# A transformer layer on 8 cores: the projection stage reads x with tokens along columns

### Which function is being tuned?

```python
# B, T, DM = 2, 4096, 2048; 16 query heads, 4 key/value heads, head size 128
n = layernorm(x)                       # (x - mean) / sqrt(var + 1e-5), per token
q, k, v = n @ wq, n @ wk, n @ wv       # the projection stage: DM x 2048, DM x 512, DM x 512
x = x + attention(q, k, v) @ wo        # online softmax over chunks of 512 keys
f = layernorm(x)
x = x + qlinear(silu(qlinear(f, w_gate)) * qlinear(f, w_up), w_down)
# qlinear: ternary weights, scale = mean(abs(w)); activations rounded to 8 bits
```

### Which lines change?

The host also hands over x transposed (DM x tokens). A block is 4 slices of DM for the 512 tokens of a chunk, 1 MB, loaded into one of two buffers. POOL subtracts the mean and DVE multiplies by the reciprocal deviation, both in place over 128x2048 f32; ACT and DVE split it into bf16 halves. The per-token mean and factor are brought along columns by two 128x128 f32 transposes per 128 tokens; ACT copies the mean to SBUF. Rows of x are still loaded, in halves of 512 KB through two half buffers, for the statistics alone. Sums of absolute values in this stage go by halves (two per group), and the buffers of stored results go from three to two.

```diff
+                if len(abs_src) < 192:
+                    abs_src.append(d[rows, c * 2048:c * 2048 + 1024])
+                    abs_src.append(d[rows, c * 2048 + 1024:(c + 1) * 2048])
+                else:
+                    abs_src.append(d[rows, c * 2048:(c + 1) * 2048])
...
-    ABS_P = 96
+    ABS_P = 192
...
-    quads_in = [[] for _ in range(NG)]
     tiles_in = [[] for _ in range(NG)]
+    blocks_in = [[] for _ in range(NG)]
     for ci in range(1, NCI):
         n = first_group[ci] - first_group[ci - 1]
-        for x in range(16):
-            s = first_group[ci - 1] + x * (n - 1) // 16
-            quads_in[s].append(16 * ci + x)
-            if x % 4 == 0:
-                tiles_in[s].append(4 * ci + x // 4)
+        for t in range(4):
+            tiles_in[first_group[ci - 1] + t * n // 16].append(4 * ci + t)
+            blocks_in[first_group[ci - 1] + (3 + t) * n // 8].append(4 * ci + t)
...
-        x_sb = sb(st, "x_sb", [128, 2 * DM], F32)
+        x_sb = sb(st, "x_sb", [128, DM], F32)
+        xt = sb(st, "xt", [128, 2 * 2048], F32)
...
-        ab = sb(st, "ab", [128, 2 * 2048], F32)
+        og = [sb(st, f"og{x}", [128, 2 * 512], BF16) for x in "hl"]
+        ab = sb(st, "ab", [128, 2 * 1024], F32)
+        mean_b = sb(st, "mean_b", [128, 512], F32)
...
-        tb = [ps(st, f"tb{i}", [128, 512], F32) for i in range(4)]
+        bn2 = sb(st, "bn2", [128, 2 * 40], F32)
+        std = sb(st, "std", [128, 40], F32)
+        rst = sb(st, "rst", [128, 40], F32)
         pb = [ps(st, f"pb{i}", [128, 512], F32) for i in range(4)]
+        mb = [ps(st, f"mb{i}", [128, 512], F32) for i in range(2)]
+        rb = [ps(st, f"rb{i}", [128, 512], F32) for i in range(2)]
...
             def load_x(j):
-                if j >= 2:
-                    SY.wait_ge(x_free, j - 1)
-                SY.dma_start(out=x_sb[:, (j % 2) * DM:(j % 2 + 1) * DM],
-                             in_=tile_rows(j)).then_inc(x_in[j % 2], 16)
+                for e in (2 * j, 2 * j + 1):
+                    if e >= 2:
+                        SY.wait_ge(x_free, e - 1)
+                    SY.dma_start(out=x_sb[:, (e % 2) * 1024:(e % 2 + 1) * 1024],
+                                 in_=tile_rows(j)[:, (e % 2) * 1024:(e % 2 + 1) * 1024]
+                                 ).then_inc(x_in[e % 2], 16)
+
+            def load_t(n):
+                ci, q = divmod(n, 4)
+                src = d_xqT if ci < 2 else d_xkvT
+                c = (ci if ci < 2 else ci - 2) * 512
+                if n >= 2:
+                    SY.wait_ge(y_lo, n - 1)
+                SY.dma_start(out=xt[:, (n % 2) * 2048:(n % 2 + 1) * 2048].rearrange(
+                                 "p (k c) -> p k c", k=4),
+                             in_=src[q * 512:(q + 1) * 512, c:c + 512].rearrange(
+                                 "(k p) c -> p k c", p=128)).then_inc(t_in[n % 2], 16)
...
             load_x(0)
-            load_x(1)
             SY.dma_start(out=identf_s[:, :], in_=d_identf).then_inc(s_cst, 16)
             SY.dma_start(out=ident_s[:, :], in_=d_ident).then_inc(s_cst, 16)
+            load_t(0)
+            load_x(1)
+            load_x(2)
             load_w(0)
-            load_x(2)
             load_x(3)
+            load_t(1)
+            for j in tiles_in[0]:
+                load_x(j)
+            load_w(1)
+            load_t(2)
+            load_t(3)
             for g in range(NG):
-                if g == 0:
-                    for j in tiles_in[0]:
-                        load_x(j)
-                    for i in items_for(1):
-                        load_w(i)
-                else:
+                if g >= 1:
                     store(g - 1)
                 if g + 1 < NG:
                     for j in tiles_in[g + 1]:
                         load_x(j)
+                    for n in blocks_in[g + 1]:
+                        load_t(n)
...
-            def turn(q):
-                j, qd = divmod(q, 4)
-                TE.wait_ge(ln_y, j + 1)
-                if q >= 4:
-                    TE.wait_ge(t_lo, q - 3)
-                for k in range(4):
-                    c = (j % 2) * DM + (qd * 4 + k) * 128
-                    t = TE.transpose(tb[q % 4][:, k * 128:(k + 1) * 128], x_sb[:, c:c + 128],
-                                     identf_s[:, :])
-                t.then_inc(t_done, 1)
-                if qd == 3:
-                    TE.wait_ge(t_done, q + 1)
-                    TE.nop().then_inc(x_free, 1)
+            def spread(j):
+                ci, t = divmod(j, 4)
+                TE.wait_ge(ln_rst, j + 1)
+                if t == 0 and ci >= 2:
+                    TE.wait_ge(m_copied, ci - 1)
+                    TE.wait_ge(y_mul, 4 * (ci - 1))
+                c = slice(t * 128, (t + 1) * 128)
+                TE.transpose(mb[ci % 2][:, c], bn2[:, 2 * j:2 * j + 1].to_broadcast([128, 128]),
+                             identf_s[:, :])
+                TE.transpose(rb[ci % 2][:, c], rst[:, j:j + 1].to_broadcast([128, 128]),
+                             identf_s[:, :]).then_inc(m_turned, 1)
 
             TE.wait_ge(s_cst, 32)
-            for q in range(16):
-                turn(q)
+            for j in range(4):
+                spread(j)
...
+                    if gi == 0 and k % 4 == 0:
+                        TE.wait_ge(y_lo, 4 * ci + k // 4 + 1)
...
-                for q in quads_in[g]:
-                    turn(q)
-
-        def quad_dst(q, x):
-            j, qd = divmod(q, 4)
-            ci, t = divmod(j, 4)
-            v = lnt[x][ci % 2][:, qd * 2048:(qd + 1) * 2048]
-            return v.rearrange("p (k c) -> p k c", k=4)[:, :, t * 128:(t + 1) * 128]
-
-        def quad_src(q):
-            return tb[q % 4][:, :].rearrange("p (k c) -> p k c", k=4)
+                for j in tiles_in[g]:
+                    spread(j)
...
+            def mean_copy(ci):
+                SE.wait_ge(m_turned, 4 * (ci + 1))
+                if ci >= 1:
+                    SE.wait_ge(y_sub, 4 * ci)
+                SE.copy(mean_b[:, :], mb[ci % 2][:, :]).then_inc(m_copied, 1)
+
+            def block_hi(n):
+                ci = n // 4
+                SE.wait_ge(y_mul, n + 1)
+                if n % 4 == 0 and ci >= 2:
                     SE.wait_ge(g_done, first_group[ci - 1])
-                SE.copy(quad_dst(q, 0), quad_src(q)).then_inc(t_hi, 1)
+                SE.copy(block_dst(n, 0), block_src(n)).then_inc(y_hi, 1)
...
+            def abs_next(a):
+                if a < ABS_P:
+                    if a >= 1:
+                        SE.wait_ge(abs_done, a)
+                    if a + 1 < ABS_P:
+                        abs_load(a + 1, ab)
+                    abs_sum(a, ab)
+
             for j in range(4):
                 root(j)
-                if j == 0:
-                    weight_hi(0)
-                for qd in range(4):
-                    quad_hi(4 * j + qd)
+            weight_hi(0)
+            mean_copy(0)
+            for n in range(4):
+                block_hi(n)
             for g in range(NG):
                 for i in items_for(g + 1):
                     weight_hi(i)
                 for j in tiles_in[g]:
                     root(j)
-                if g < ABS_P:
-                    if g >= 1:
-                        SE.wait_ge(abs_done, g)
-                    abs_load(g + 1, ab) if g + 1 < ABS_P else None
-                    abs_sum(g, ab)
+                for n in blocks_in[g]:
+                    if n % 4 == 0:
+                        mean_copy(n // 4)
+                abs_next(2 * g)
+                for n in blocks_in[g]:
+                    block_hi(n)
                 SE.wait_ge(g_done, g + 1)
-                if g >= 3:
-                    SE.wait_ge(o_st[g % 3], 32 * (g // 3))
-                SE.copy(og[0][:, (g % 3) * 512:(g % 3 + 1) * 512],
+                if g >= 2:
+                    SE.wait_ge(o_st[g % 2], 32 * (g // 2))
+                SE.copy(og[0][:, (g % 2) * 512:(g % 2 + 1) * 512],
                         pb[g % 4][:, :]).then_inc(p_hi, 1)
-                for q in quads_in[g]:
-                    quad_hi(q)
+                abs_next(2 * g + 1)
...
-            def norm(j):
-                c = j % 2
-                x = x_sb[:, c * DM:(c + 1) * DM]
-                VE.wait_ge(x_in[c], 16 * (j // 2 + 1))
-                for k in range(4):
-                    VE.bn_stats(bn6[:, 24 * c + 6 * k:24 * c + 6 * (k + 1)],
-                                x_sb[:, c * DM + 512 * k:c * DM + 512 * (k + 1)])
+            def stats(j):
+                c = 24 * (j % 2)
+                for e in (2 * j, 2 * j + 1):
+                    VE.wait_ge(x_in[e % 2], 16 * (e // 2 + 1))
+                    for k in (2 * (e % 2), 2 * (e % 2) + 1):
+                        t = VE.bn_stats(bn6[:, c + 6 * k:c + 6 * (k + 1)],
+                                        x_sb[:, 512 * k:512 * (k + 1)])
+                    t.then_inc(x_free, 1)
                 VE.drain()
```

(189 more changed lines are left out.)

### Where does the old version spend its time?

One profiled execution on the slowest core, in us unless ns is written; L12 is line 12 of the kernel. 1 busy time (PEld: TensorE's weight loads), 2 busy tenths in 40 slices (PEclk: granted clock), 3 DMA queues, 4 the chain that ended last, 5 costly groups with the idle time before them and its releaser, 6 DMA issues.

```text
span 4166.5 us, 56750 instructions; the slowest of 8 cores (4119.5 to 4166.5 us)
## 1 busy us (share of the span) xinstructions
PE 3813.6 (92%) x18730; PEld 1921.6 (46%) x19098; DVE 2242.7 (54%) x3343; ACT 1954.6 (47%) x3018; POOL 90.2 (2%) x85
## 2 busy tenths in 40 slices
PE   6899999999959999999998899999999999678888
PEld 3344444444425656656564344444444444233333
DVE  5444333333127777777775256556666664793323
ACT  3444333333228889888897123344444443122212
POOL 0000000000000000000000000000000000120000
PEclk8999999999979999999999899999999999888999
DMA  6887544444463353343331756366666663775543
GB/s 184 242 240 233 168 162 163 158 164 154 135 183 114 111 151 115 120 155 110 116 108 60 243 164 209 125 166 193 190 189 190 190 192 109 258 280 173 162 134 129
DMA packets 378445, 691.82 MB, mean 166 GB/s; under 512 B 84016, under 2 KB 190768, under 8 KB 346416
## 3 DMA queue, kind: packets, MB, share of 16 engines
q1 hardware_dynamic: 341296, 453.27, 36.1%
q10 hardware_dynamic: 36864, 234.90, 16.8%
HBM read 604.21 MB, written 83.89 MB: 165 GB/s over the span
## 4 chain that ended last, share of the span: by engine, by line
PE 77%; DMA 9%; DVE 4%; issue 3%; ACT 3%; DVEq 3%; SPq 1%; ACTq 0%; POOL 0%; POOLq 0%; PEldq 0%
PE fb L928 21%; PE db L1276 6%; PE tp L519 5%; PE pb L276 4%; PE pb L277 4%; PE pb L275 4%; DMA out<-ro 3%; PE pb L281 3%; PE pb L282 3%; PE op L538 3%; PE pb L280 3%; PE sp L508 2%; PE fb L885 2%; PE sp L509 2%; PE fb L886 2%
## 5 line engine op out<-in xcount | busy, mean ns | idle before, releaser
L1276 PE MATMUL db<-wd,hq 128*128 128x512 bf16 x2007 | 480.1, 400 | 109.2 <-DVE wd L1308 76.7
L579 DVE TENSOR_TENSOR ptl<-tp,pth 128x512 bf16<-128x512 f32 x576 | 397.5, 690 | 231.6 <-ACT pth L626 224.7
L928 PE MATMUL fb<-xqt,wgq 128*128 128x512 bf16 x2006 | 460.4, 379 | 2.9 <-ACT xqt L982 0.6
L928 PE MATMUL fb<-xqt,wuq 128*128 128x512 bf16 x2007 | 459.8, 379 | 2.2
L618 ACT ACTIVATE s_ring<-s_ring,nb 128x512 f32<-128x512 f32 x576 | 417.5, 725 | 0.0
L385 DVE TENSOR_TENSOR ogl<-pb,ogh 128x512 bf16<-128x512 f32 x96 | 66.4, 692 | 617.7 <-ACT ogh L338 617.6
L106 ACT ACTIVATE ab<-ab 128x2048 f32<-128x2048 f32 x192 | 367.6, 1914 | 49.7 <-DMA ab<-wuT 31.6
L626 ACT CAST pth<-tp 128x512 bf16<-128x512 f32 x576 | 333.0, 578 | 106.8 <-PE tp L519 105.5
L1276 PEld LDWEIGHTS db<-wd,hq 128*128 128x128 bf16 x2048 | 206.6, 102 | 382.7 <-issue 167.2
L519 PE MATMUL tp<-identf_s,s_ring 128*128 128x128 f32 x2304 | 349.1, 274 | 24.0 <-DVE ptl L579 23.1
L519 PEld LDWEIGHTS tp<-identf_s,s_ring 128*128 128x128 f32 x2304 | 278.7, 141 | 160.7 <-issue 73.8
(11 more groups left out here) (130 smaller groups left out, 6315.9 us busy)
## 6 DMA issues: line engine op xcount, KB each, us to landing
ab<-wgT ACTq DMA_DIRECT2D x64, 1024.0 KB, 6.4
ab<-wuT ACTq DMA_DIRECT2D x64, 1024.0 KB, 5.3
ab<-wdT ACTq DMA_DIRECT2D x64, 1024.0 KB, 4.8
wf<-wgT SPq DMA_DIRECT2D x64, 1024.0 KB, 6.6
wf<-wuT SPq DMA_DIRECT2D x64, 1024.0 KB, 6.6
wdf<-wdT SPq DMA_DIRECT2D x64, 1024.0 KB, 6.4
wf<-wq SPq DMA_DIRECT2D x32, 1024.0 KB, 9.5
x_sb<-x_kv SPq DMA_DIRECT2D x32, 1024.0 KB, 8.1
```

What stands on the lines that cost most here:

```text
L579: VE.tensor_tensor(pt[1][:, c], tp[e % 2][:, :], pt[0][:, c], op=OP.subtract).then_inc(a_lo, 1)
L928: t = TE.matmul(out, w[:, k * 512 + it * 128:k * 512 + (it + 1) * 128], xt[:, k * 512:(k + 1) * 512], start=(k == 0), stop=(k == KCH - 1))
L1276: mm = TE.matmul(bank[t][:, :], hq[:, c:c + 128], wd[:, w:w + 512], start=(q == 0 and k == 0), stop=(q == 15 and k == 3))
```

### What were the times without the change?

| what | value |
|---|---|
| time, median of 3 runs | 4178.4 us |
| profiled execution, its own time / its span | 4168.14 us / 4166.5 us |
| busy over the span | PE 92%, DVE 54%, ACT 47%, POOL 2% |
| first projection matmul starts (timeline) | 49.98 us |
| waits of PE up to 1150 us | on L356 (normalised rows) 47.1 us in 8 waits; on L361 17.5 us in 3 |
| first transposes of two successive k/v chunks in the chain of waits | 453.52 and 545.78 us |
| longest weight loads in the chain of waits, q chunks | 13.27, 14.30, 13.74 us |
| 1 MB load of rows of x_kv, issue to landing (median) | 8.1 us |
| 1 MB load of wq, issue to landing (median) | 9.5 us |

### What did the forecast say?

PE was taken to bound the k/v chunks, and loads as much as PE the q chunks. 4178 - 30 - 7 + 32 gave about 4173 us, put at 4168 for weight waits hidden under the later start; range 4122 to 4212.

### What happened to the run time?

Run time went up by 2.1%.

The changed kernel is slower: it takes 1.0207 of the time before (95% interval 1.018 to 1.0234), about 4265 us (1.0207 x 4178.4) against 4178.4 us. The prediction was 4168 us with a range up to 4212 us. In some executions of either kernel the cores of one die run at a lower clock and take longer; such executions are left out of every ratio here, and where the profiled execution was one (the changed kernel's, and those of two experiments), rows are read on a core of the other die, here core 5 (span 4224.5 us).

A forecast was written before the change was run, and what follows sets the result against it.

The forecast's parts named there:

- The k/v chunks: In the seven k/v chunks carrying them, 58 us of transposes go, about half returns as a new wait: net 30 us gained.
- the prediction's slow case: Extra q-chunk loads delay weight tiles 5 us in each of eight double-load groups; k/v wait eats the whole gain: about 4230.
- The q chunks: In the q chunks some 17 us of transposes go, about 10 us is lost to extra loads: net 7 us gained.
- The extra bytes: In the q chunks 8 MB more is loaded at an already high DMA share, about 10 us lost.
- The start: Before the first group, statistics and block work delay its end from near 61 to near 95 us: 32 us lost.
- the terms -30, -7 and +32 us: Net changes forecast for the k/v chunks (30 gained), the q chunks (7 gained) and the start (32 lost).

### Why was the prediction wrong?

The main cause of the slowdown is not added work, and bandwidth only in part: loads are waited for one after the other. SBUF space for the column blocks was taken by halving the row buffers and the tiles for the sums of absolute values, and with half a tile per buffer loads that used to overlap other work became links in a ring. With all bytes kept and four orders changed (weights ahead of rows in the queue, whole tiles for the sums, one tile of statistics per group, a block's low half right behind its product), the same kernel took 0.9921 of the time before (0.9897 to 0.9945) instead of 1.0207. That the halving began it is read from the program and the chains of waits; no run put the row buffers back to their size.

- **The k/v chunks: the mechanism was right, the size was off.** The prediction had 8.3 us of transposes leave each chunk, 58 us in all, and half of it come back as a wait for the second tile's statistics. The saving was right: with that wait gone a chunk took 84.2 to 84.8 us instead of 92.3. But the whole saving came back, as the prediction's slow case had it. PE waited 44.0 us in 14 waits, 3.1 us each, where 2 to 3 us were forecast; the load of half a tile of rows took 5.7 us in the median, where 5 us were estimated. The sum also left out that PE restarted at the lower clock level (1.2 GHz) after some of these waits: after one of 3.4 us seven matmul starts stood 0.43 us apart, where they stand 0.22 us apart at 2.4 GHz. That happened after 8 of the 14 waits and cost about 12 us in all. 44 and 12 us come to 56 us, close to the 58 us saved. With the tiles one per group, the kernel took 1.0058 of the time before: 62 us regained. That is the most that any of the four orders brought.
- **The q chunks: the step that failed.** The prediction counted 17 us of transposes out and 10 us of extra bytes in, a net gain of 7 us; the two chunks lost 62 us. It treated the loads as bandwidth and did not follow the queue that issues them. PE's waits in these chunks rose from 37.2 to 86.4 us, and its granted clock between 100 and 200 us fell from 0.94 to 0.85. In the groups at the start of a chunk the weight load stands behind a row load that waits for a half buffer, which DVE frees after statistics that stand behind the previous weights' low half. A group took 20 us instead of 11 to 15. Weights ahead of rows in the queue alone regained 23 us. A second ring then showed: ACT sums two halves per group, and the second half's load, 7.7 to 7.9 us, is awaited within the group, ahead of the next weights' cast; DVE and SyncE's loads wait in turn for that cast. Whole tiles, loaded right after the sum before, regained 27 us more, and those groups took 10 to 12 us. The predicted gain of 7 us was not reached even so: with all four orders the two chunks took 392 us, where they took 381 us before the change. What is left shows in the groups that process a block, where the weight load still stands behind a store and a block's load: the eight groups of the second chunk among which its blocks fall took 108 us, where they took 91 us before. No run tested that order.
- **The extra bytes: the rival that was priced as the slow side.** The prediction's way to a slower end, 4230 us and so above its own range, was that the extra loads delay the weights in the groups with two weight tiles. The eight groups of the first q chunk in which two weight tiles are cast lost nothing: together they took 108.4 us, where they took 109.7 us before. With three quarters of the added bytes left out, 25 us came back, but the slow groups at the start of a chunk still took 18 to 20 us. With every byte loaded and the two rings opened, DMA ran at 266 GB/s where the changed kernel had 197 and the kernel before 247. The bytes lengthen a load; that costs where a load is awaited alone.
- **The start: right.** The first group was put near 95 us and ended at 90.3 us, where it had ended at 62.0: 28 us lost, 32 forecast. The third and fourth block were put at 18 us each; one took 14.5 us, since a block's load took 5 us and POOL 4.5 us, where 8 and 5.6 us were forecast. About 8 us of the 28 are DVE's order: with the low half of a block right behind its product the first group ended at 82.2 us.

Summed: the terms -30, -7 and +32 us were measured as 0, +62 and +28, 90 us in all on the two cores compared, where the time rose by 87 us.

### What carries over to other kernels?

Before a buffer is halved to make room, follow each queue in the order of issue: a wait ahead of a load delays the loads behind it, on whatever buffer (here 23 us, regained by the order alone). A ring of load, cast, statistics and next load shows as a period per group well above PE's work (here 20 us against 10 to 11) while the DMA share falls; when the share falls and the bytes rise, look at the order first and at bandwidth second. Loads that can start early go ahead in the queue of loads that must wait, and work that needs a buffer twice is spread so that each use finds its data there.

### What did the runs show of the hardware?

DVE's subtraction of two SBUF operands over 128x2048 took 2.29 us alone and 4.33 to 6.39 us in the 11 cases where POOL's subtraction over the same size had started first. One of them, in the kernel after, POOL's line and then DVE's:

```profile
697.38 4.53 POOL L448 TENSOR_TENSOR xt<-xt,mean_b 128x2048 f32<-128x2048 f32 x1 [4.00 <-DMA xt<-x_kv_cols]
```

```profile
697.86 6.20 DVE L411 TENSOR_TENSOR lntl<-xt,lnth 128x2048 bf16<-128x2048 f32 x1 [2.09 <-ACT lnth L343]
```

DVE starts 0.48 us behind POOL and ends 2.15 us after POOL has ended (697.38 + 4.53 = 701.91 against 704.06), about as long as it takes alone. The Trainium skill's page "SBUF — State Buffer" (section on who interferes with whom) says that a DVE instruction with two SBUF inputs contends with a GpSimd instruction (POOL in the profile) that reads SBUF; this trace agrees. The one that starts first keeps its time: in the 7 cases where a subtraction of DVE's had started before POOL's, DVE took 2.29 us and POOL 5.6 to 6.4 us. DVE's product, one of whose operands lies in PSUM, kept its 2.29 us in the one case where it started inside POOL's subtraction. In the k/v chunks all this cost no time: with the statistics of one tile per group and these overlaps still there, PE waited 1.7 us in all of those chunks. Alone, POOL's subtraction took 4.5 us, less than the 5.6 us that the prediction doubled from a smaller one.
